# The beginning of attention: later weight loads, earlier weight splits, two engines for the first low parts, and matmuls in TensorE's pause

**Trace summary.** The page is one execution under the profiler, slowest core; times in us unless marked ns, Lnnn a source line. Parts: engine busy times, 40 slices in busy tenths (PEclk is TensorE's granted clock), DMA queues, the critical chain, the costliest instruction groups (busy, mean ns, idle before and its releaser), DMA issues. The chain is left out here.

```text
span 1472.2 us, 30356 instructions
## 1 busy us (share of the span) xinstructions
PE 1429.3 (97%) x12048; PEld 1282.3 (87%) x12048; DVE 1109.3 (75%) x1955; ACT 811.0 (55%) x1468; POOL 447.0 (30%) x450
## 2 busy tenths in 40 slices
PE   8989999999999999999899999989999999999998
PEld 4578888787888888887799999989999999999998
DVE  4588777787778787778976766897766667688887
ACT  3266666666666766677655555574434333454331
POOL 3276666667666766666200000000000000000000
PEclk9999999999999999999999999999999999999999
DMA  8534454434444444455444444445755566589885
GB/s 279 151 96 102 98 128 102 112 93 116 95 109 99 113 102 95 109 123 157 154 152 164 169 172 173 181 158 193 274 199 191 203 222 243 196 313 303 302 295 179
DMA packets 126894, 247.15 MB, mean 168 GB/s; under 512 B 13977, under 2 KB 36505, under 8 KB 126753
## 3 DMA queue, kind: packets, MB, share of 16 engines
q1 hardware_dynamic: 122720, 241.56, 52.6%
q10 hardware_dynamic: 4032, 3.66, 0.8%
HBM read 114.58 MB, written 79.72 MB: 132 GB/s over the span
## 5 line engine op out<-in xcount | busy, mean ns | idle before, releaser
L572 POOL TENSOR_TENSOR prob_lo<-prob,prob_hi 128x512 f16<-128x512 f32 x256 | 301.5, 1181 | 149.8 <-ACT prob L705 148.9
L698 ACT ACTIVATE prob_hi<-key_score 128x512 f16<-128x512 f32 x320 | 191.3, 598 | 131.9 <-PE key_score L1039 130.6
L2502 PE MATMUL sum_b<-op,w 128*128 128x256 f32 x1728 | 218.0, 284 | 1.6 <-DVE op L2004 1.3
L926 PE MATMUL lin<-h_parts,wqk 128*128 128x512 f32 x768 | 215.7, 404 | 3.5 <-POOL h_parts L532 2.8
L2502 PEld LDWEIGHTS sum_b<-op,w 128*128 128x128 f32 x1728 | 211.4, 192 | 2.7 <-DVE op L2004 1.5
L880 DVE TENSOR_REDUCE row_max<-score 128x1 f32<-128x512 f32 (+2 forms) x384 | 180.2, 498 | 22.9 <-PE score L1026 22.7
L705 ACT ACTIVATE prob<-key_score 128x512 f32<-128x512 f32 x320 | 190.7, 596 | 0.0
L926 PEld LDWEIGHTS lin<-h_parts,wqk 128*128 128x128 f32 x768 | 140.4, 192 | 32.6 <-DVE h_parts L753 4.7
L1026 PE MATMUL score<-stack 96*128 96x512 f32 (+3 forms) x512 | 154.8, 363 | 0.0
L2502 PE MATMUL sum_e<-op,w 128*128 128x256 f32 x1152 | 146.8, 284 | 3.3 <-issue 1.4
L2502 PE MATMUL sum_a<-op,w 128*128 128x256 f32 x1152 | 145.5, 284 | 0.9 <-issue 0.8
(11 more groups left out here) (166 smaller groups left out, 2590.4 us busy)
## 6 DMA issues: line engine op xcount, KB each, us to landing
stack<-qk_parts SPq DMA_DIRECT2D x384, 128.0 KB, 2.4
late_op_whole<-y_dram SPq DMA_DIRECT2D x40, 512.0 KB, 5.0
y_dram<-u_c SPq DMA_DIRECT2D x32, 512.0 KB, 3.2
blk<-y_dram SPq DMA_DIRECT2D x32, 512.0 KB, 4.1
y_dram<-y_sum SPq DMA_DIRECT2D x24, 512.0 KB, 3.1
x_tiles<-x SPq DMA_DIRECT2D x32, 256.0 KB, 3.3
attn_dram<-o_rows SPq DMA_DIRECT2D x32, 256.0 KB, 2.5
x_dram<-res_tiles SPq DMA_DIRECT2D x8, 1024.0 KB, 8.5
```

Of the source, the lines that this page charges most:

```text
L572: nc.gpsimd.tensor_tensor(prob_lo[:, key[1] % 2, u, :], prob[:, u, :], prob_hi[:, key[1] % 2, u, :], ALU.subtract).then_inc(lo_pool, 1)
L698: nc.scalar.activation(prob_hi[:, q % 2, u, :], bank[:], ACT.Exp, scale=SOFTMAX_SCALE, bias=P_SHIFT)
L926: mm = nc.tensor.matmul(lin_bank_of((QK, f))[:], wqk[:, wl, c, at:at + P], h[:, hl, c, :], start=(c == 0 and k == 0), stop=(c == NC_ - 1 a ...
L2502: mm = nc.tensor.matmul(dst, w[:, wl, c, cols], data[:, dl, c, :], start=begin, stop=end, skip_group_check=again)
```

**Starting point.**

- time, median of 3 runs: 1472.52 us (1472.03 to 1473.81)
- profiled execution, its own time: 1473.96 us
- profiled execution, its span: 1472.2 us
- TensorE matmul busy: 1429.3 us (97%)
- VectorE busy: 1109.3 us (75%)
- ScalarE busy: 811.0 us (55%)
- GpSimd busy: 447.0 us (30%)
- DMA, mean over the span: 168 GB/s

**Task.**

```python
mod = (_silu(L0_c) @ L0_wmod).reshape(L0_c.shape[0], 6, 1, -1)
sa, ca, ga, sb, cb, gb = (mod[:, 0], mod[:, 1], mod[:, 2], mod[:, 3], mod[:, 4], mod[:, 5])
ga = (2 * (ga >= 0) - 1) * jnp.maximum(jnp.abs(ga), 0.25)
gb = (2 * (gb >= 0) - 1) * jnp.maximum(jnp.abs(gb), 0.25)
h = _layernorm(x, axis=-1) * (1 + ca) + sa
x = x + ga * _L0_attn_ref(h, L0_attn_W_attn, L0_attn_W_proj)
h = _layernorm(x, axis=-1) * (1 + cb) + sb
x = x + gb * _L0_ffn_ref(h, ...)   # three linear layers, 512-1024-1024-512, ReLU between
```

**Patch.** The sync queue waits for the last row tile before it issues the six weight loads. ScalarE copies weight blocks 0 and 1 between the shift row and the scale row; VectorE makes their low parts before it takes the columns. The low parts of the modulated tiles 0 and 3 of batch 0 are made by VectorE, those of tiles 1 and 2 by GpSimd as before. The first query and key items are ordered by halves, and TensorE runs six matmuls on a free bank after the last transposes.

```diff
@@ constants
     WARM_UP = 16
+    STAY_WARM = 6
+    FIRST_LOW = (0, NC_ - 1)
@@ sync
             load_x(0)
+            sp.wait_ge(x_in[NT - 1], 16)
             for k, first in enumerate(W_ORDER):
@@ gpsimd, low_part
                     c = item[1]
+                    if n == 0 and c in FIRST_LOW:
+                        return
@@ gpsimd
             for item in before_first():
                 low_part(0, item)
+            pool.wait_ge(h_low, NC_ - len(FIRST_LOW))
+            pool.wait_ge(first_low, len(FIRST_LOW))
+            pool.sem_inc(h_low, len(FIRST_LOW))
             pool.wait_ge(h_low, NC_)
@@ scalar
-            for j in range(2):
-                take_row(0, j)
+            take_row(0, 0)
             weights_high(0)
+            weights_high(1)
+            take_row(0, 1)
             for item in before_first():
                 after_item(0, item, very_first=True)
-                if item == (TURN, 1):
-                    weights_high(1)
@@ vector
+            def first_low_part(c):
+                dve.wait_ge(lin_taken, LIN_CREDITS + lin_no(0, (TURN, c)) + 1)
+                nc.vector.tensor_tensor(h[:, 1, c, :], full_of(0, c), f32(h[:, 0, c, :]), ALU.subtract)\
+                    .then_inc(first_low, 1)
@@ vector
             normalise(0, range(NT))
+            weights_low(0)
+            weights_low(1)
             take_columns(0)
             dve.wait_ge(mod_taken, 2)
             take_mod(0)
-            weights_low(0)
             for item in before_first():
                 after_item(0, item)
-                if item == (TURN, 1):
-                    weights_low(1)
+                if item[0] == TURN and item[1] in FIRST_LOW:
+                    first_low_part(item[1])
@@ tensor, qk_terms
-                if f == 0:
+                if f == 0 and n:
                     pe.wait_ge(h_low, NC_ * n + c + 1)
+                elif f == 0 and c in FIRST_LOW:
+                    pe.wait_ge(first_low, FIRST_LOW.index(c) + 1)
+                elif f == 0:
+                    pe.wait_ge(h_low, c)
@@ tensor
+            def stay_warm():
+
+                for _ in range(STAY_WARM):
+                    nc.tensor.matmul(key_bank[1][:], ident_bf[:], ident_bf[:].unsqueeze(1).broadcast_to([P, NT, P]),
+                                     start=True, stop=True)
@@ tensor
-            first_items[NC_:3 * NC_] = [item for pair in zip(qk(0), qk(1)) for item in pair]
+            first_items[NC_:3 * NC_] = [(QK, f, c) for half in ((0,), (1,), (2, 3)) for f in (0, 1) for c in half]
             for item in first_items:
                 do_item(0, item)
                 if item == (TURN, 1):
                     mod_columns(0)
+                if item == (TURN, NC_ - 1):
+                    stay_warm()
```

More of the change, by code:

```diff
@@ L246, in layer_program @@
         mem.sem(n) for n in ("aggr_done", "var_ready", "rstd_ready", "x_norm", "mod_ready"))
-    lin_done, lin_act, lin_taken, h_low = (mem.sem(n) for n in ("lin_done", "lin_act", "lin_taken", "h_low"))
+    lin_done, lin_act, lin_taken, h_low, first_low = (
+        mem.sem(n) for n in ("lin_done", "lin_act", "lin_taken", "h_low", "first_low"))
     v_mid_ready, v_split = (mem.sem(n) for n in ("v_mid_ready", "v_split"))
```

**After the run.** Change in run time: -0.2%.

| | before | after |
|---|---|---|
| time, median of 13 executions each | 1471.74 us (1470.50 to 1474.36) | 1470.33 us (1466.08 to 1473.34) |
| ratio after / before | | 0.998 (0.9972 to 0.9989) |
| span of the profiled execution | 1472.2 us | 1468.7 us |
| TensorE matmul busy | 1429.3 us | 1428.4 us |

The kernel became a little faster. The ratio stands for 2.9 us (1471.74 x 0.002), its interval for 1.6 to 4.1 us; the two medians alone differ by 1.41 us, because single executions of one kernel lie up to 7 us apart. What that scatter goes along with is shown further down.

The account below looks back on a forecast made before the run. TensorE, busy for 97% of the span, was taken as the bound. Earlier starts in the first 30 us, with the second projection group at 27.4 instead of 30.12, summed to 2.7 us gained: 1469.8 us, between 1468.3 and 1471.7.

Parts of the forecast that it names:

- The condition row: Program start: the second condition row, begun 0.58 us late at 13.22, follows the first directly; gain about 0.6 us.
- The first split: VectorE's first split, begun at 20.01 behind a weight remainder, ends near 20.0 instead of 20.8; first projection near 20.7, not 22.26.
- the 1.22 us remainder in front of the first split: VectorE's weight remainder ahead of its first split at 20.01: moving it ahead gains another 0.2 us.
- The end of the group near 27.4: First 24 projection matmuls end near 27.4 instead of 29.40; the next group starts at 27.4 instead of 30.12.
- the new wait: First projection group: TensorE waits about 0.7 us for GpSimd's second low part, ready near 22.9.
- the forecast wait of 0.2 for the third low part: First projection group: TensorE waits 0.2 us for GpSimd's third low part.
- The wait of 0.72 us for the first query tile's bank: Before the second projection group: this wait goes, as the query tile is finished 1.4 us ahead of the key tile.
- The six matmuls in the pause keep the clock up: Before the first projection: TensorE's 2.81 us pause shrinks to about half a microsecond; 24 matmuls need 5.75 us, not 7.14.
- The sum: The program start taken together: a gain of 2.7 us for the kernel.
- The feared side, weights landing too late: Program start: held-back weights land after the second condition row, columns come 1.5 us late, kernel ends at 1473.5; slower: chance 0.05.

**Why the prediction was right, and where it was not.**

The forecast was 1469.8 us, a gain of 2.7; measured were 1470.33 us and a ratio of 0.998 (0.9972 to 0.9989). The main cause of the outcome is the earlier start of TensorE's second group of projections: 27.11 us instead of 30.11. TensorE is busy for 97% of the span, so those 3.0 us stay until the end, where the profiled spans differ by 3.5. They come from several parts, of which the largest is that the weight splits stand ahead of the modulation columns. Runs that undid one part each (the matmuls in the pause were also added alone) gave:

| part | what undoing it (or doing it alone) showed |
|---|---|
| weight splits moved ahead of the columns | 1.0 us (28.11 against 27.11 when put back) |
| weight loads held back until the rows are in | 0.7 us (27.83 when not held back) |
| query tile finished 1.4 us ahead of the key tile | 0.6 us (27.74 when alternating again) |
| six matmuls in TensorE's pause | 0.6 us when added alone to the kernel before; 0.0 when taken from the changed one, in the executions profiled |
| low parts by two engines | 0.2 us (27.26 with GpSimd alone) |

Undone one at a time the parts add up to 2.5 of the 3.0 us. They act on the same waits, so the rest belongs to no single part. Each number is from one trace.

Point by point:

- **The condition row, forecast 0.6 us earlier: right.** The first transposes came 0.85 us earlier, and 0.72 of it went when the weight loads were not held back.
- **The first split, forecast near 20.0 and first projection near 20.7: right.** Measured: 19.82 and 20.65. VectorE's low part took 0.69 us, forecast 0.65. But the reason given for the splits' place, the 1.22 us remainder in front of the first split, was priced at 0.2 us and is a small part of what the place is worth. Putting the two weight splits back delayed the first split by 0.1 us, and the second projection group by 1.0. It was the second remainder, of which the forecast said nothing, that cost: TensorE stood idle for 0.96 us until the key weights' low part was there (about 0.7 of the 1.0 us, an estimate), and VectorE's work on it stretched GpSimd's low part beside it from 1.29 to 2.19 us (the other 0.3). The forecast had GpSimd's second tile ready near 22.9 without saying that this needed the second remainder out of the way.
- **The end of the group near 27.4, next group at once: right, 0.3 us better.** GpSimd was ready at 22.64 instead of 22.9, so the new wait was 0.40 and not 0.7; the forecast wait of 0.2 for the third low part did not appear. The wait of 0.72 us for the first query tile's bank went, and came back to the hundredth when the query and key items alternated again.
- **The six matmuls in the pause keep the clock up: wrong as a certainty, likely right on average.** The step said that the six matmuls shrink the pause to about half a microsecond (0.75 measured), so that the 24 matmuls need 5.75 us and not 7.14. Without them the changed kernel had a pause of 2.05 us and still the clock at 1.00 (one trace). Added alone to the kernel before they raised the mean clock from 0.9947 to 0.9968, a little more than one fall to 0.50 accounts for (it loses 1.7 us of clock, 0.0012 of the whole). In the changed kernel the means are 0.9964 with and 0.9951 without them, a difference of 0.0013 with a standard error of 0.0008, so there it is not shown. And a fall at this place costs less than the difference of the two lengths (1.4 us), because GpSimd's low parts were slow too: 0.6 us. The sum holds all the same, because it adds up the changed kernel's own path, in which the clock was 1.00; what it had wrong is the share of these matmuls in it.
- **What the sum left out: the scatter behind the start.** The rest of the program was taken as fixed. It is not. Between batches TensorE pauses for 1.5 to 2.6 us, and after some of these pauses the clock falls. The changed kernel's five executions with a mean clock of 0.998 or more took 1466.1 to 1468.8 us, its eight with 0.996 or less 1469.6 to 1473.3. This is larger than the gain. It can account for two medians that show 1.4 us of a lead that the trace shows as 3.0, and for a ratio whose interval reaches from 1.6 to 4.1 us. That the true difference is exactly the 3.0 us of the traces is not shown; the interval holds it. With this scatter it is luck that the forecast time and the measured median lie only 0.5 us apart.
- **The feared side, weights landing too late:** it did not happen. ScalarE waited 0.45 and 0.46 us for the two weight blocks and was done at 16.16; by the profile it took the scale row at 16.06, which is 0.80 us sooner than before, so the two weight copies did not hold the row up.

**What to carry to other kernels.**

TensorE is busy almost throughout here, and what it gained in its first pauses was still there at the end of the trace. So for such a kernel walk the start item by item: who holds the operand that arrives last, and what else is in that engine's list ahead of it. Ask it of every operand: the second weight remainder, needed by the first key matmul, cost more than the one that stood in front of the first split. Move VectorE's subtractions of two operands in SBUF into a stretch in which GpSimd is idle: here one of them cost GpSimd 0.90 us and VectorE nothing. When single executions scatter by more than the gain, judge a part by where a fixed landmark of the trace moves, and judge the clock by many executions, not by one trace.

**What the runs showed of the hardware.**

**Whether the clock falls after a pause is not fixed by the pause.** The same pause between the first and the second batch (TensorE waits 2.64 us for VectorE) stands in both kernels. Timeline and windows (in the windows the granted clock is the third number from the end), first the kernel before, then after:

```profile
98.05 0.66 PE L916 MATMUL lin<-ident,x_tiles 128*128 128x128 f32 x4 [2.64 <-DVE h_parts L753]
```

```profile
98.00:99.00 1.00, 0.95 (x17) 0.94 (x18) 0.95 (x3) 0.67 (x1) 0.93 (x1) 1.00 0.83 199
99.00:100.00 1.00, 1.00 (x20) 0.99 (x17) 0.52 (x1) 0.56 (x1) 1.00 (x2) 1.00 0.91 203
```

```profile
93.55 1.11 PE L930 MATMUL lin<-ident,x_tiles 128*128 128x128 f32 x4 [2.64 <-DVE h_parts L761]
```

```profile
94.00:95.00 1.00, 1.00 (x12) 0.93 (x11) 0.96 (x2) 0.22 (x2) 1.00 (x2) 0.50 0.87 197
95.00:96.00 1.00, 1.00 (x17) 0.97 (x15) 0.26 (x2) 0.71 (x1) 1.00 (x2) 0.50 0.86 201
```

In one the clock stays at 1.00 (2.4 GHz), in the other it falls to 0.50 (1.2 GHz), and the four transposes behind the pause take 1.11 us instead of 0.66. The reverse happened at 62.66 against 59.74 us, after waits of 0.93 and 0.99: the kernel before fell to 0.50, the changed one did not, and the lead grew from 2.92 there to 4.50 at these transposes, so this fall cost 1.6 us:

```profile
64.00:65.00 1.00, 1.00 (x4) 0.81 (x3) 0.00 (x0) 0.47 (x1) 0.45 (x1) 0.50 0.00 0
```

The profiled executions of the eight kernels had 30 such falls ahead of the one at the end of the program, 2 to 5 in each. The changed kernel without the six added matmuls had 2, the kernel before and the changed one with all low parts on GpSimd had 5. Of the 56 pauses between batches, 1.5 to 2.7 us long, 22 had a fall at their end or just behind it, mostly at other batches from kernel to kernel. Five of the other eight falls came at one place, where the output projection starts, after waits of 1.0 and 0.7 us about 2 us apart. The Trainium skill, page "TensorE: Matmul & The Clock Gate", section "What's actually happening", says that the activity window runs freely and does not reset with the kernel; by that rule an equal pause can meet the window at another place each time, and the two traces fit it. It would also allow a single trace without the added matmuls to keep its clock.

**VectorE and GpSimd hold each other up.** A low part of 128x512 took VectorE 0.69 us at 19.86, with GpSimd idle, and 1.69 us at 22.75, with GpSimd's low part running from 22.60 to 23.89. From 23.89 to its end at 24.44 are 0.55 us, and alone it needs 0.69, so it did hardly anything before GpSimd was done. The other way round GpSimd needed 2.19 us behind a VectorE remainder that ran from 21.29 to 22.50, and 1.29 otherwise. The Trainium skill, page "SBUF — State Buffer", section "Who interferes with whom", calls the port pair that the two share an exclusive lock; the numbers here agree. VectorE's splits out of the accumulator bank (0.80 us each, at 21.19) ran beside GpSimd's 1.29 without slowing it.
